# TensorE multiplies the identity with itself 3, 2, 9 and 5 times in four waits ahead of the last MLP

## The chip, the cores and the metric

The kernel runs on all eight cores of one Trainium2 chip, two dies of four cores. Each core has four of the 32 sequences and the whole set of weights, and no core talks to another. The metric is the device time in microseconds of the slowest core, from start to end of one execution. A profiled execution also gives each core's span, from its first to its last instruction, which is a little shorter than the time.

Engines are named as in the profile: PE is TensorE's products, PEld its weight loads, DVE is VectorE, ACT is ScalarE, POOL is GpSimd, SP issues most of the DMAs. The granted clock (PEclk) is the share of TensorE's full clock that it was given; it has two levels here, 1.00 and 0.50.

## The reference, cut to what matters

Four layers are run one after the other on 32 sequences of 64 tokens with 256 features: a 1x1-convolution attention, a decoder layer with two cross attentions and an MLP, a grouped-query attention with a layer norm, and a layer of latents that attend over context and latents. The change stands near the end of the last one, which computes

```
attn_out = attn_out @ out_w + out_b + residual
out = rmsnorm(attn_out, postnorm_w)
out = gelu(out @ mlp_w1 + mlp_b1) @ mlp_w2 + mlp_b2
return out + residual
```

All of it is float32. The identity products of the change are not part of this and are read by nothing.

## The kernel before, in words

A core holds 256 token rows as two pairs of 128 (PAIRS is 2) and splits 256 features into two halves (KT is 2). Every engine has its own program, written out by hand in `phase_first` (layers one and two) and `phase_last_layers` (layers three and four); the order of the calls at the end of the PE program is the order in which PE works, and semaphores tie the engines together. PE executes in that order, so an instruction that waits holds all behind it.

The last attention is worked in four units, numbered 4 to 7, one for each sequence. For unit 7 PE turns the eight 128x128 blocks of exponentials (`turn`, L1131), ACT and DVE copy the turned blocks out of PSUM (L1327, L1442), and PE multiplies them with values and ones in narrow pieces of 32 columns (`latent_context`, L1212 and L1217). `open_result` (L1231) then opens the sums of the final product with the bias, from a single row of ones. DVE inverts and divides (L1404, L1410), and `latent_outputs(1)`, the output projection of the second pair, runs at L1086.

What follows is a chain through four engines: `add_latent` on DVE (L1447) adds the residual, `add_squares` on ACT (L1345) sums the squares, `scale_rms` on POOL (L1057, L1059) makes the root, `scale_output` on DVE (L1451) scales. `turn_outputs(p)` on PE (L1236) turns the scaled rows of pair p; the first pair's are ready early and are turned right behind `latent_outputs(1)`, the second's wait for that chain. ACT and DVE split the turned rows into a high and a low part (L1378, L1495), for the float32 precision of the MLP is had from three rounded products each.

`hidden` (L1254) is the first half of the MLP: 48 products of 256 columns. After every twelve, ACT applies gelu twice (L1382) and DVE makes the high and low parts (L1500, L1502). `result` (L1270) is the second half, 48 products of 256 columns. DVE adds the residual (L1506) and SP stores.

Identity products exist in the kernel already: at its start, PE multiplies the identity with itself 17 times before the first data have come, and four times more later (`keep_busy` in `phase_first`, L549). Each float32 product of this kind has two MATMUL records in the trace.

Of the kernel before, what the change touches and what calls it, by code (L numbers as in the profile page):

```python
# [13 lines left out]
CORES, BATCHES, T, D, P = 8, 32, 64, 256, 128  # L14
NB = BATCHES // CORES
PAIRS = NB * T // P
# [9 lines left out]
BANK, PSUM_BANKS = 512, 8  # L26
# [117 lines left out]
def split_products(lhs_hi, lhs_lo, rhs_hi, rhs_lo):  # L144

    return [(lhs_hi, rhs_hi), (lhs_hi, rhs_lo), (lhs_lo, rhs_hi)]
# [21 lines left out]
def wait_block(engine, G, n):  # L168

    v = SPLIT_BY_VECTOR[n]  # L170
    engine.wait_ge(G.low_by_vector if v else G.low_by_pool, lows_before(n, v))
# [802 lines left out]
def phase_last_layers(nc, G, g, w, out):  # L974

    CHUNKS, TILES, ROWS, BY_ACT = 8, 4, 32, (0, 1, NB)
    with Mem(nc, "last", G.psum) as m:
        one = m.sb("one", [1, P])
        feat_f = m.sb("feat_f", [P, KT, TOK])
# [12 lines left out]
        banks = [m.ps(f"bank{n}") for n in range(PSUM_BANKS)]  # L992
# [24 lines left out]
        def place(unit):  # L1017

            return unit // 2 % PAIRS, unit % 2, unit % NB

        def copies_by_dve(unit):

            return sum(1 for n in range(unit + 1) if n not in BY_ACT)
# [4 lines left out]
        with nc.Block() as block:  # L1028
# [54 lines left out]
            def _(pe):  # L1083
                def accumulate(out, products):
                    for n, (a, b) in enumerate(products):
                        mm = pe.matmul(out, a, b, start=(n == 0), stop=(n == len(products) - 1))  # L1086
                    return mm
# [32 lines left out]
                def turn(unit):  # L1120

                    pe.wait_ge(exp_done, unit + 1)
                    if unit in (0, NB):
                        pe.wait_ge(shifted, unit + 2)
                    before = unit - 2 if unit < NB else unit - 1
                    if 2 <= unit < 2 * NB - 1:
                        pe.wait_ge(pt_act, before + 1)
                        if copies_by_dve(before):
                            pe.wait_ge(pt_dve, copies_by_dve(before))
                    for j in range(CHUNKS):  # L1130
                        mm = pe.transpose(t_ps[unit][:, j, :], soft[:, unit % NB, j * P:(j + 1) * P], G.ident[:, :])  # L1131
                    mm.then_inc(t_psum, 1)

                def wait_context(unit):
                    pe.wait_ge(pt_act, unit + 1)
                    if copies_by_dve(unit):
                        pe.wait_ge(pt_dve, copies_by_dve(unit))
                    if unit in (0, NB + 2):
                        pe.wait_ge(shifted, unit + (NB if not unit else 2))
# [66 lines left out]
                def latent_context(unit):  # L1206
                    p, b, half = place(unit)
                    wait_context(unit)
                    for c in range(2):
                        for e in range(2):  # L1210
                            for i in range(TILES):
                                pe.matmul(c_ps[unit][ROWS * i:ROWS * (i + 1), c, :], G.v3_bd[:, p, b, TILES * c + i, 2 * e:2 * e + 2, :].rearrange("p x d -> p (x d)"),  # L1212
                                          pt[:, half, 2 * i + c, e * T:(e + 1) * T], start=(e == 0), stop=(e == 1))
                    for c in range(2):
                        for e in range(2):
                            for i in range(TILES):
                                mm = pe.matmul(sum_ps[unit][ROWS * i:ROWS * (i + 1), c, :], G.ones3[:, 2 * p + b, 2 * e:2 * e + 2, :].rearrange("p x d -> p (x d)"),  # L1217
                                               pt[:, half, 2 * i + c, e * T:(e + 1) * T], start=(e == 0), stop=(e == 1))
                    mm.then_inc(c_psum, 1)

                def latent_outputs(p):
                    pe.wait_ge(divided, PAIRS + p + 1)
                    accumulate(o_ps[PAIRS + p], [(ot[:, PAIRS + p, c, :], w.wo[:, c, :]) for c in range(2)]).then_inc(o_psum, 1)

                def open_result():

                    pe.wait_ge(one_made, 1)
                    pe.wait_ge(pt_act, 2 * NB)
                    pe.wait_ge(pt_dve, copies_by_dve(2 * NB - 1))
                    for p in range(PAIRS):  # L1230
                        pe.matmul(result_ps[p], one[:, :], w.b2_row[:, :], start=True, stop=False)  # L1231

                def turn_outputs(p):
                    pe.wait_ge(rms_done, p + 1)
                    for k in range(KT):
                        mm = pe.transpose(r_ps[p][k], rms_out[:, p, k * P:(k + 1) * P], G.ident[:, :])  # L1236
                    mm.then_inc(r_psum, 1)

                def halves(n, c):
                    n += len(BLOCKS)  # L1240
                    return (t[:, n % RING, :].rearrange("p (k c) -> p k c", c=c) for t in (G.w_hi, G.w_lo))

                def hidden():

                    pe.wait_ge(feat_ready, KT * PAIRS)
                    for j in range(2):
                        wait_block(pe, G, len(BLOCKS) + j)
                        hi, lo = halves(j, BLOCK // KT)
                        for u in range(2):
                            for i in range(2):  # L1250
                                at = slice((2 * u + i) * P, (2 * u + i + 1) * P)
                                for k in range(KT):
                                    for t, (a, x) in enumerate(split_products(hi[:, k, at], lo[:, k, at], feat_hi[:, k, :], feat_lo[:, k, :])):
                                        mm = pe.matmul(hid_ps[2 * j + u][:, i * TOK:(i + 1) * TOK], a, x, start=(k == 0 and t == 0),  # L1254
                                                       stop=(k == KT - 1 and t == 2))
                            mm.then_inc(hid_psum, 1)

                def result():
                    for j in range(2):
                        wait_block(pe, G, len(BLOCKS) + 2 + j)  # L1260
                        hi, lo = halves(2 + j, D)
                        tiles = [(f, p) for f in range(FT // 2) for p in range(PAIRS)]
                        if j:

                            tiles.sort(key=lambda t: t[1])
                        for f, p in tiles:
                            n = j * FT // 2 + f
                            pe.wait_ge(act_ready, n // 2 + 1)
                            for t, (x, a) in enumerate(split_products(act_hi[:, n, pair_tokens(p)], act_lo[:, n, pair_tokens(p)], hi[:, f, :], lo[:, f, :])):
                                mm = pe.matmul(result_ps[p], x, a, start=False, stop=(n == FT - 1 and t == 2))  # L1270
                            if n == FT - 1:
                                mm.then_inc(result_psum, 1)
# [31 lines left out]
                latent_outputs(0)  # L1304
                latent_context(6)
                turn(7)
                latent_context(7)
                open_result()
                latent_outputs(1)
                for p in range(PAIRS):  # L1310
                    turn_outputs(p)
                hidden()
                result()

# [308 lines left out]
```

## Time and profile before

| | us |
|---|---|
| median of 3 runs | 245.8 (245.2 to 265.77) |
| profiled execution, its own time | 243.57 |
| span of its slowest core (core 2) | 241.9 |
| spans of the eight cores | 238.6 to 241.9 |
| PE busy on core 2 | 218.4, 90% |
| DVE, ACT, POOL busy on core 2 | 145.3, 130.7, 115.4 |

Read the span first, then which engine is busy in which stretch: PE is busy for most of the span but its records overlap and are not PE at its peak. The profiled execution took 2.2 us less than the median of the runs, and 1.7 us of its time lie outside the span. The row of granted clocks on the page, in 40 slices of 6.05 us, is at its top save in three slices: one at 199.6 us and two at 217.7 and 223.8 us, of which the last two belong to the stretch that the change touches.

### The profile page before, as it was taken

To read this page: it belongs to the slowest core of one execution; us is meant where nothing else is said; L and a number is where in the kernel's file an instruction comes from. 1 tells how busy PE (TensorE), PEld (TensorE's weight loads), DVE (VectorE), ACT (ScalarE), POOL (GpSimd) and SP (SyncE) were. 2 spreads that over 40 slices of the span, in tenths; PEclk is the share of its full clock that TensorE was granted. 3 is DMA by queue.
4 is the path that set the end of the run, shared out by engine and by line. 5 is a ranking of instruction groups with operands and counts; after the bars stand their busy time and mean duration, and the time that the engine had idled before them with its cause. 6 is when DMAs were issued, how large, how long until landed. Compare 5 with 4: busy or idle time off the path is not lost. (4 is left out here: it accounts for less than half of the span.)

```text
span 241.9 us, 5216 instructions; the slowest of 8 cores (238.6 to 241.9 us)
## 1 busy us (share of the span) xinstructions
PE 218.4 (90%) x2102; PEld 193.6 (80%) x2102; DVE 145.3 (60%) x292; ACT 130.7 (54%) x245; POOL 115.4 (48%) x84
## 2 busy tenths in 40 slices
PE   7799999989999999999999997998859898676895
PEld 7599787979999998798989996787637586563794
DVE  1699655546773727746787824262595869963261
ACT  2389675567583674566555655784374035521440
POOL 4267999536447259952854657320900277011000
PEclk9999999999999999999999999999997999996599
DMA  6996866498996235552442223000000000000001
GB/s 146 278 334 232 282 200 204 133 285 274 216 230 233 81 89 173 173 176 90 104 159 89 88 89 87 0 3 0 1 0 3 0 3 0 8 3 0 0 3 43
DMA packets 9599, 27.30 MB, mean 113 GB/s; under 512 B 1667, under 2 KB 2917, under 8 KB 9318
## 3 DMA queue, kind: packets, MB, share of 16 engines
q1 hardware_dynamic: 9142, 26.34, 36.8%
q10 hardware_dynamic: 432, 0.61, 0.9%
q8 instruction: 17, 0.28, 0.5%
q14 instruction: 8, 0.07, 0.1%
HBM read 26.67 MB, written 0.28 MB: 111 GB/s over the span
## 5 line engine op out<-in xcount | busy, mean ns | idle before, releaser
L319 POOL TENSOR_TENSOR g_w_lo<-g_w_raw,g_w_hi 128x1024 fp32r<-128x1024 f32 x35 | 83.0, 2389 | 50.5 <-ACT g_w_hi L610 50.5
L610 ACT ACTIVATE g_w_hi<-g_w_raw 128x1024 fp32r<-128x1024 f32 x40 | 41.5, 1061 | 4.2 <-DMA g_w_raw<-in_stream 2.1
L411 PE MATMUL psum<-g_w_hi,first_ot_hi 128*128 128x256 f32 x80 | 23.4, 292 | 0.0
L411 PE MATMUL psum<-g_w_hi,first_ot_lo 128*128 128x256 f32 x80 | 22.6, 282 | 0.0
L411 PE MATMUL psum<-g_w_lo,first_ot_hi 128*128 128x256 f32 x80 | 22.5, 282 | 0.0
L877 DVE SCALAR_TENSOR_TENSOR first_ot_lo<-psum,g_cols,first_ot_hi 128x256 fp32r<-128x256 f32 x32 | 13.4, 476 | 7.7 <-ACT first_ot_hi L729 7.7
L634 ACT ACTIVATE first_q_sb<-psum,g_cols 128x256 f32<-128x256 f32 x32 | 13.2, 474 | 8.9 <-PE psum L381 8.9
L381 PE MATMUL psum<-first_feat_hi,g_w_hi 128*128 128x256 f32 x80 | 16.7, 290 | 0.5 <-ACT first_act_raw L644 0.5
L381 PE MATMUL psum<-first_feat_hi,g_w_lo 128*128 128x256 f32 x80 | 16.0, 281 | 0.0
L381 PE MATMUL psum<-first_feat_lo,g_w_hi 128*128 128x256 f32 x80 | 15.9, 280 | 0.0
L479 PE MATMUL psum<-first_pt,g_values_place 128*128 128x128 f32 x128 | 15.9, 277 | 0.0
L729 ACT ACTIVATE first_ot_hi<-psum,g_cols 128x256 fp32r<-128x256 f32 x32 | 13.1, 484 | 4.9 <-PE psum L479 4.8
L479 PEld LDWEIGHTS psum<-first_pt,g_values_place 128*128 128x128 f32 x128 | 14.9, 192 | 0.8 <-issue 0.7
L809 DVE TENSOR_SCALAR g_keys_place<-psum,g_cols 128x128 f32<-128x128 f32 x32 | 9.0, 344 | 10.8 <-PE psum L381 10.8
L411 PEld LDWEIGHTS psum<-g_w_hi,first_ot_hi 128*128 128x128 f32 x80 | 15.1, 189 | 0.2
L411 PEld LDWEIGHTS psum<-g_w_lo,first_ot_hi 128*128 128x128 f32 x80 | 15.1, 189 | 0.0
L411 PEld LDWEIGHTS psum<-g_w_hi,first_ot_lo 128*128 128x128 f32 x80 | 15.1, 188 | 0.0
L846 DVE TENSOR_TENSOR g_values_place<-psum,first_v_spread 128x512 f32<-128x512 f32 x16 | 11.0, 688 | 6.4 <-PE psum L394 6.3
L381 PEld LDWEIGHTS psum<-first_feat_hi,g_w_hi 128*128 128x128 f32 x80 | 12.3, 188 | 1.5 <-issue 1.0
L394 PE MATMUL psum<-g_w_hi,first_ctx_hi 128*128 128x512 f32 x32 | 13.2, 414 | 0.2 <-DVE g_values_place L846 0.2
L712 ACT ACTIVATE psum<-psum 128x520 f32<-128x520 f32 x8 | 4.7, 588 | 16.0 <-DVE psum L861 16.0
L381 PE MATMUL psum<-first_ctx_hi,g_w_hi 128*128 128x256 f32 x64 | 13.3, 290 | 0.0
(219 smaller groups left out, 552.1 us busy)
## 6 DMA issues: line engine op xcount, KB each, us to landing
g_w_raw<-in_stream SPq DMA_DIRECT2D x40, 512.0 KB, 4.8
first_v_spread<-v_rows SPq DMA_DIRECT2D x2, 1024.0 KB, 6.6
g_wq<-in_wq SPq DMA_DIRECT2D x2, 256.0 KB
g_wo<-in_wo SPq DMA_DIRECT2D x2, 256.0 KB
first_ctx_tok<-in_ctx_tok ACTq DMA_DIRECT2D x1, 256.0 KB, 4.4
g_x_res<-in_x_tok SPq DMA_DIRECT2D x1, 256.0 KB, 4.3
g_ctx_f<-in_ctx_f ACTq DMA_DIRECT2D x1, 256.0 KB, 6.6
first_w<-in_w SPq DMA_DIRECT2D x1, 256.0 KB, 6.4
```

What stands on the lines that cost most here:

```text
L319: pool.tensor_tensor(lo, G.w_raw[:, n % RAW_RING, :], hi.bitcast(F32), ALU.subtract).then_inc(G.low_by_pool, 1)
L381: mm = pe.matmul(fill_ps[f % 2][:, i * TOK:(i + 1) * TOK], w, x, start=(t == 0), stop=(t == 3 * KT - 1))
L394: mm = pe.matmul(fill_ps[f % 2], x, w, start=(k == 0 and t == 0), stop=(k == KT - 1 and t == 2))
L411: mm = pe.matmul(o_ps[:, p, :], x, w, start=False, stop=final)
L479: mm = pe.matmul(c_ps[:, h, :, u, :], v_sb[:, g, u, h * K1:(h + 1) * K1], pt[:, n % 2, h, u, :, :].rearrange("p r t -> p (r t)"), start=Tr ...
L610: act.activation(halves(n)[0], G.w_raw[:, n % RAW_RING, :], ACT.Copy).then_inc(G.w_high, 1)
L634: last = act.activation(q_sb[:, n % 2, h, :], fill_ps[f % 2][:, i * TOK:(i + 1) * TOK], ACT.Identity, bias=col(G, "bq", a * H1 + HG * g + h))
L712: act.activation(s_two, s_two, ACT.Exp, scale=q_scale).then_inc(exp_done, 1)
L729: last = act.activation(ot_hi[:, j % 2, h, :], c_ps[:, h, :, :, :].rearrange("p r u t -> p (r u t)"), ACT.Identity, bias=col(G, "bias_v", ...
L809: last = dve.tensor_scalar(turned_batches(k_sb[:, h, :, 0:T])[:, u], fill_ps[f % 2][:, at:at + P].rearrange("p (r t) -> p r t", t=T), col( ...
L846: dve.tensor_tensor(v_sb[:, n, p, :], fill_ps[f % 2], v_spread[:, n * HG * K1:(n + 1) * HG * K1], ALU.add).then_inc(fill_moved[f % 2], 1)
L877: last = dve.scalar_tensor_tensor(ot_lo[:, j % 2, h, :], c_ps[:, h, :, :, :].rearrange("p r u t -> p (r u t)"), col(G, "bias_v", a * H1 + ...
```

## The change

PE gets a function that multiplies the identity (128x128, float32) with itself a given number of times into the first 128 columns of a PSUM bank, opening the sum anew each time. It waits for nothing, signals nothing, and nobody reads what it writes. It is called in four places: 3 times between the turning and the context of unit 7, and 2 times between `open_result` and `latent_outputs(1)`, both into bank 3; 9 times after the first pair's rows are turned and 5 times after the second's, both into bank 7, which `hidden` overwrites later.

```diff
+    BUSY_BANK, KEPT_BUSY = 3, (9, 5)
...
+                def keep_busy(bank, count):
+
+                    for _ in range(count):
+                        pe.matmul(banks[bank][:, 0:P], G.ident[:, :], G.ident[:, :], start=True, stop=True)
...
                 turn(7)
+                keep_busy(BUSY_BANK, 3)
                 latent_context(7)
                 open_result()
+                keep_busy(BUSY_BANK, 2)
                 latent_outputs(1)
-                for p in range(PAIRS):
+                for p, count in enumerate(KEPT_BUSY):
                     turn_outputs(p)
+                    keep_busy(PSUM_BANKS - 1, count)
                 hidden()
                 result()
```

## Rows read from the trace of the kernel before

**Rows 1.** Spans and mean granted clock of two cores.

```profile
core 2: 241.9 us, clock 0.972
...
core 7: 240.6 us, clock 0.986
```

**Rows 2.** Chain that ended last, core 2: start us, us, what.

```profile
225.37 7.94 PE psum L1254 x48
233.31 5.77 PE psum L1270 x48
```

**Rows 3.** Stretches of core 2: length, then PE, PEld, DVE, ACT, POOL busy, granted clock, DMA.

```profile
216.00:219.30 3.30, 2.16 (x68) 1.63 (x68) 2.17 (x4) 0.43 (x1) 0.00 (x0) 1.00 0.02 5
219.30:221.20 1.90, 1.90 (x5) 1.44 (x6) 0.00 (x0) 0.00 (x0) 0.00 (x0) 0.55 0.00 0
...
225.37:229.70 4.33, 4.33 (x20) 4.33 (x21) 0.45 (x2) 1.71 (x3) 0.00 (x0) 0.50 0.00 0
```

**Rows 4.** Timeline of PE on core 2: start us, us, instructions, [idle before <-releaser].

```profile
214.71 1.09 PE L1131 MATMUL psum<-g_ident,last_soft 128*128 128x128 f32 x8
...
216.67 0.65 PE L1212 MATMUL psum<-last_pt,g_keys_place 128*32 128x64 f32 x32 [0.87 <-DVE last_pt L1442]
...
217.71 1.13 PE L1231 MATMUL psum<-g_b_row,last_one 1*128 1x256 f32 x4
219.30 1.92 PE L1086 MATMUL psum<-g_wo,last_ot 128*128 128x256 f32 x4 [0.47 <-DVE last_ot L1410]
221.02 0.63 PE L1236 MATMUL psum<-g_ident,last_rms_out 128*128 128x128 f32 x2
223.58 0.69 PE L1236 MATMUL psum<-g_ident,last_rms_out 128*128 128x128 f32 x2 [1.93 <-DVE last_rms_out L1451]
225.37 0.58 PE L1254 MATMUL psum<-last_feat_hi,g_w_hi 128*128 128x256 f32 x1 [1.10 <-DVE last_feat_lo L1495]
```

**Rows 5.** Stretches of core 7, columns as in rows 3.

```profile
218.90:220.90 2.00, 1.53 (x7) 0.96 (x6) 0.74 (x3) 0.00 (x0) 0.00 (x0) 1.00 0.00 0
...
224.60:227.90 3.30, 3.30 (x15) 3.30 (x16) 0.00 (x0) 1.19 (x2) 0.00 (x0) 0.50 0.00 0
```

**Rows 6.** Timeline of PE on core 7.

```profile
216.93 0.65 PE L1212 MATMUL psum<-last_pt,g_keys_place 128*32 128x64 f32 x32 [0.87 <-DVE last_pt L1442]
219.56 1.13 PE L1086 MATMUL psum<-g_wo,last_ot 128*128 128x256 f32 x4 [0.47 <-DVE last_ot L1410]
220.53 0.38 PE L1236 MATMUL psum<-g_ident,last_rms_out 128*128 128x128 f32 x2
223.05 0.44 PE L1236 MATMUL psum<-g_ident,last_rms_out 128*128 128x128 f32 x2 [2.14 <-DVE last_rms_out L1451]
224.59 0.58 PE L1254 MATMUL psum<-last_feat_hi,g_w_hi 128*128 128x256 f32 x1 [1.10 <-DVE last_feat_lo L1495]
```

**Rows 7.** Core 2, identity products: L549 (ns min/median/max, first and last start), then timeline.

```profile
L549 PE MATMUL psum<-g_ident x42: 275/275/582, 1.5 to 8.7; 128*128 128x128 f32 x42
...
1.52 1.86 PE L549 MATMUL psum<-g_ident 128*128 128x128 f32 x7 [1.52 <-POOL g_ident L304]
...
5.80 1.17 PE L549 MATMUL psum<-g_ident 128*128 128x128 f32 x9
```

**Rows 8.** Timeline of core 2: two products of the MLP, seventeen apart.

```profile
225.75 0.42 PE L1254 MATMUL psum<-last_feat_lo,g_w_hi 128*128 128x256 f32 x1
...
229.38 0.41 PE L1254 MATMUL psum<-last_feat_hi,g_w_hi 128*128 128x256 f32 x1
```

**Rows 9.** Timeline of core 2: gelu, its table, and the split.

```profile
224.95 1.28 ACT L1382 ACT_TABLE_LOAD   x1
...
230.47 0.84 ACT L1382 ACTIVATE last_act_raw<-psum,g_cols 128x256 f32<-128x256 f32 x2 [1.29 <-PE psum L1254]
...
231.34 0.43 DVE L1500 CAST last_act_hi<-last_act_raw 128x512 fp32r<-128x512 f32 x1 [0.97 <-ACT last_act_raw L1382]
...
231.80 0.69 DVE L1502 TENSOR_TENSOR last_act_lo<-last_act_raw,last_act_hi 128x512 fp32r<-128x512 f32 x1
```

## The prediction

> **What bounds the kernel now.** First the spans: the time is that of the slowest core, here core 2 with 241.9 us; core 7 ended at 240.6 with a higher mean clock [rows 1]. Then the chain of waits: on core 2 it ends in the two halves of the last MLP, 48 products at L1254 and 48 at L1270, both of 256 columns. They took 7.94 and 5.77 us [rows 2]. As many products of the same shape should take the same time, so about 2 us are lost in the first half, and the granted clock tells where: core 2 has its full clock, 2.4 GHz, until the output projection at 219.30, a clock of 0.55 on the mean in the 1.90 us of that projection, and 0.50, the lower level of 1.2 GHz, in the first 4.33 us of L1254, in which 20 products ran [rows 3].
>
> The timeline says what PE did before that fall: eight transposes, a wait of 0.87 us, narrow products of 32 columns, products of a single row, a wait of 0.47 us, and only then products that fill the array [rows 4]. Core 7 did the same work in the same order, but there the projection at 219.56 ran at the full clock, in 1.13 us against 1.92 [rows 4 to 6]. Its clock was still at 1.00 up to 220.90; it was at the lower level in the 3.30 us from 224.60, in which 15 products of L1254 ran [rows 5], so it fell around the wait of 2.14 us for the second pair's scaled rows or the one of 1.10 us behind it [rows 6]. Which core falls early is not told by the program, so I expect that it differs between executions; with eight cores, the slowest is likely one that falls early.
>
> **The price of the lower clock.** Seventeen products of L1254 further on, 225.75 has become 229.38, so one takes 0.2135 us at the lower level [rows 8]; L1270 gives 5.77 / 48 = 0.120 at the full one [rows 2]. Each product at the lower level costs 0.0935 us more.
> - Core 2, ahead of the MLP: from the projection to the first product of L1254 it took 225.37 - 219.30 = 6.07 us [rows 4]; core 7, at the full clock up to its long wait at least, took 224.59 - 219.56 = 5.03 [rows 6]. Loss: 1.04.
> - Core 2, in the MLP: 20 x 0.0935 = 1.9. Together 2.9; with the full clock it would end at 239.0.
> - Core 7, in the MLP alone: 15 x 0.0935 = 1.4; it would end at 239.2. It is the later one because its stretch begins later (L1212 at 216.93 against 216.67 [rows 4, 6]), so it sets the end.
>
> **What the change adds.** 19 identity products, 38 records, on PE's queue alone: no wait, no semaphore, no DMA, no other engine. Price of one record: at the kernel's start, where PE does nothing but these, seven records span 1.86 us, (1.86 - 0.58) / 6 = 0.213 from start to start at first, and later nine span 1.17, (1.17 - 0.275) / 8 = 0.112 [rows 7]. So one product costs 0.224 us at the full clock and 0.427 at the lower. Since PE works in order, each group must fit into its wait, or what stands behind it comes late:
> - 3 products, 0.67 us, between turning and context of unit 7. The eight transposes start at 214.71 and their last result is there at 215.80; the context waits until 216.67, which is 0.87 [rows 4]. It fits with 0.2 to spare.
> - 2 products, 0.45 us, in the 0.47 us ahead of the projection [rows 4]. Between 0, if they start while the last one-row product still drains, and 0.15 us late, if they do not. I take 0, as records overlap in every group above.
> - 9 products, 2.02 us, in the 2.14 us ahead of the second pair's transposes [rows 6]. They fit with 0.1 to spare; that wait ends with a chain over DVE, ACT and POOL that no identity product touches.
> - 5 products, 1.12 us, in the 1.10 us ahead of L1254 [rows 6]: 0 if they overlap the transposes' drain, 0.15 late otherwise. I take 0.
>
> Lateness in all: 0 to 0.3 us. If the clock holds, nothing else is on the path. What they buy is the granted clock: the record spacing at the start fell from 0.213 to 0.112 while PE had only identity products to do [rows 7], so such products do raise it in this very kernel, though they multiply mostly zeros. I take it that what raises it also keeps it up.
>
> Here a rule speaks against the two small groups. In the 3.30 us before core 2's fall PE was recorded busy for 2.16, and no wait was above 0.87 [rows 3, 4]. The Trainium skill (TensorE: Matmul & The Clock Gate, section Why this matters for your kernels) puts a fall in mid-kernel down to long idle gaps between bursts of products. By that rule the 3 and the 2 would change nothing and the early fall would stay, which is the second case below; the trace disagrees as far as it goes, for core 2 fell ahead of its long gap.
>
> **Who is late next.** Twelve products of L1254 at the full clock take 12 x 0.120 = 1.44 us. For them ACT takes 0.84 and DVE 0.43 + 0.69 = 1.12 [rows 9], so neither becomes the bound. The table of gelu, 1.28 us from 224.95, is loaded at 226.23 [rows 9]; the first twelve products, started at 225.37 [rows 4], would end at 226.8 at the earliest. The cover is 0.6 us, so I cost it at nothing.
>
> **The sum.** Slowest core before 241.9, after 239.2 (core 7): 2.7 us less. The profiled execution took 243.57, hence 240.9 for one like it. The median of the runs shown, 245.8, stands 2.2 above that execution; with the same gain it becomes 243.1 us, 1.1% less.
>
> **The rivals.**
> 1. *The clock holds on all cores* (forecast): 243.1. For it: [rows 7], and the groups fill most of every wait. Its own range: the lateness takes 0.3 off the gain; upwards, a core may fall early and find its clock again late, 1.04 + 28 x 0.0935 = 3.7 us (28 products is a guess, by 8 more than core 2's). With the runs' own spread (from 245.2) that is 241.5 to 243.6. Chance 0.78.
> 2. *The early fall comes anyway, and identity products at the lower clock stand in the way*: slower than before. Place: the 9 and the 5, behind a projection already at 0.5. On core 2 the first pair's transposes start at 221.02 [rows 4]; two at 0.213 and 18 records at 0.213 end at 225.28, where the second pair's were due at 223.58: 1.7 late. Two transposes and 10 records more end at 227.84, where L1254 was due at 225.37: 2.5 late. If the MLP then still starts at the lower level, span 244.4 and 248.3 in the median's terms; if the identity products have raised the clock by then, as at the start, 1.9 comes back and it is 246.4. It decides from the point where a core has fallen before its projection. Against it: five products that fill the array now stand just ahead of that point. Chance 0.10.
> 3. *The early fall is averted, the late one is not*: core 2 keeps the 1.04 and ends at 240.9; core 7 loses its 1.4 as before and its 5 identity products take 2.13 in place of 1.12, about 1.0 late, 241.6. That is 244.8 to 245.5. For it: 2.14 and 1.10 us of waiting, with little but one group in each. Chance 0.08.
> 4. *Nothing happens*, the clock being set by something other than PE's work, or another engine taking over in the MLP: 245.8. [Rows 5 and 9] speak against both. Chance 0.04.
>
> **How the numbers follow.** The likeliest case gives 243.1. The range reaches from its lower end, 241.5, to 245.8, which takes in the third and fourth cases and leaves out the second. What a measurement of this kernel can tell from no change is about 2%, 4.9 us. No case reaches that on either side: faster needs a loss of the slowest core almost twice that of core 2; slower would need 250.7, above the upper end of the second case by 2.4. I give 0.03 to each for what differs from one execution to the next, and 0.94 to within 2%.
>
> **What would show it.** In the profile after: a granted clock of 1.00 on every core from the turning of unit 7 to the end; L1086's last four records in 1.13 us on all of them; L1254 in about 5.8 us, as L1270; a stretch from projection to L1254 near 5.0; identity records 0.112 apart. Wrong would be a clock of 0.50 in any of these stretches on the core that ends last, or waits of 0 ahead of the second transposes and L1254 with those starting later than the chain allows.

## The result, and the profile after

The changed kernel takes 241.95 us (median of 6 runs, 241.42 to 242.29), against 246.08 for the kernel before beside it: a ratio of 0.9859 with a 95% interval of 0.9821 to 0.9898. The ratio leaves out executions in a slower state of the chip, such as one of 265.77 us of the kernel before, and by it 3.5 us are gained, where the medians differ by 4.1. The forecast was 243.1 within 241.5 to 245.8, and "within 2%". The profiled execution took 242.29 us, 1.6 of them outside the span.

The page of its slowest core, core 1: the span and the row of granted clocks in 40 slices.

```profile
span 240.7 us, 5292 instructions; the slowest of 8 cores (237.3 to 240.7 us)
...
PEclk9999999999999999999999999999997999999999
```

Of the three slices below the top, the two in the last tenth of the span are gone; the one in layer three is still there. The chain that ended last, core 1 (start us, us, what; compare [rows 2]):

```profile
221.37 0.97 PE psum L1087 x4
...
225.13 1.12 PE psum L1229 x10
226.24 5.95 PE psum L1260 x48
232.19 5.71 PE psum L1276 x48
```

Lines have moved by one to nine: L1260 and L1276 were L1254 and L1270, L1087 was L1086, L1229 is the identity product. In the chain the first half of the MLP has come down from 7.94 to 5.95 us, and now takes about as long as the second, 5.71. Stretches of core 1 (length, then PE, PEld, DVE, ACT, POOL busy, granted clock, DMA), from the context of unit 7 to the end of L1260:

```profile
218.50:221.20 2.70, 2.63 (x72) 2.15 (x73) 1.57 (x3) 0.00 (x0) 0.00 (x0) 1.00 0.03 6
221.20:222.40 1.20, 1.20 (x9) 1.05 (x8) 0.03 (x1) 0.00 (x0) 0.00 (x0) 1.00 0.00 0
222.40:224.70 2.30, 2.17 (x21) 1.98 (x19) 0.81 (x3) 1.02 (x4) 0.74 (x2) 1.00 0.00 0
224.70:226.20 1.50, 1.50 (x12) 1.35 (x12) 1.06 (x4) 1.02 (x3) 0.00 (x0) 1.00 0.00 0
226.20:232.00 5.80, 5.80 (x49) 5.77 (x49) 2.56 (x5) 3.41 (x7) 0.00 (x0) 1.00 0.01 3
```

The clock stands at 1.00 in all five, where core 2 had 0.55 and 0.50 [rows 3]. The timeline of PE on the same core (start us, us, instructions, idle before) shows how the groups lie in their waits; [rows 4, 6] answer to it:

```profile
218.57 0.65 PE L1213 MATMUL psum<-last_pt,g_keys_place 128*32 128x64 f32 x32 [0.20 <-DVE last_pt L1451]
...
220.66 0.71 PE L1229 MATMUL psum<-g_ident 128*128 128x128 f32 x4
221.21 1.13 PE L1087 MATMUL psum<-g_wo,last_ot 128*128 128x256 f32 x4
222.17 0.38 PE L1242 MATMUL psum<-g_ident,last_rms_out 128*128 128x128 f32 x2
222.39 2.17 PE L1229 MATMUL psum<-g_ident 128*128 128x128 f32 x18
224.69 0.44 PE L1242 MATMUL psum<-g_ident,last_rms_out 128*128 128x128 f32 x2
224.96 1.28 PE L1229 MATMUL psum<-g_ident 128*128 128x128 f32 x10
226.23 0.39 PE L1260 MATMUL psum<-last_feat_hi,g_w_hi 128*128 128x256 f32 x1
```

From L1087 to L1260 it is 5.02 us, as on core 7 before (5.03, [rows 6]), and the same 5.02 or 5.03 on all eight cores; L1260, from its first product to the first of L1276, takes 5.80 or 5.81 on all eight (before, 7.78 on core 2 by the same measure). So the groups cost nothing on the path, not even those of 2 and 5, for which 0.15 us each had been left open.

### The profile page after: what moved, and what is told of

It is laid out like the page before. It is cut to its first block and busy times, and to the rows that moved or that the text cites. A ratio compares the mean times of both kernels' runs of the same rounds, so it can differ in the third digit from the quotient of the medians.

```text
span 240.7 us, 5292 instructions; the slowest of 8 cores (237.3 to 240.7 us)
## 1 busy us (share of the span) xinstructions
PE 220.2 (91%) x2140; PEld 196.3 (82%) x2140; DVE 145.9 (61%) x292; ACT 130.8 (54%) x245; POOL 115.5 (48%) x84
## 5 line engine op out<-in xcount | busy, mean ns | idle before, releaser
L319 POOL TENSOR_TENSOR g_w_lo<-g_w_raw,g_w_hi 128x1024 fp32r<-128x1024 f32 x35 | 84.0, 2417 | 51.0 <-ACT g_w_hi L610 51.0
```

Of the source, the lines that this page charges most:

```text
L319: pool.tensor_tensor(lo, G.w_raw[:, n % RAW_RING, :], hi.bitcast(F32), ALU.subtract).then_inc(G.low_by_pool, 1)
```

## The experiments

All ratios are to the kernel before, run beside each kernel on the same chip; the edits shown are to the changed kernel, and lines between them are left out. The time that L1254 or L1260 takes is counted from its first product to the first of the second half, and a core is said to fall when its granted clock goes from 1.00 to 0.50. Two readings are used throughout: the profiled execution, and the mean granted clock that every execution lists for every core. One short fall gives 0.993, be it in layer three (core 1 of the changed kernel) or near the end (cores 4 and 6 of the kernel before), so a core below 0.99 has fallen twice or for long; counts of such cores are lower bounds for the falls near the end, and only the profiled execution says where a core fell.

### Short groups alone, long groups alone

```diff
+    BUSY_BANK, KEPT_BUSY = 3, (0, 0)     # short only: 3, 2, 0, 0
...
+                keep_busy(BUSY_BANK, 0)              # long only: 0, 0, 9, 5
```

> Only the groups of 3 and 2; the 9 and the 5 are left out. Theory A (identity products keep the granted clock up, each group where it stands): no core falls before its last output projection, so L1086's last four records take 1.13 us on all cores, but cores still fall in the long wait behind it, and 13 to 28 products of L1254 run at 0.2135 us in place of 0.120: 1.2 to 2.6 us of the 3.5 us gain are missing on the slowest core, so ratio to the kernel before 0.990 to 0.998. Rival B (only long idle gaps bring the clock down, the short groups do nothing): the early falls stay, ratio 1.00. Rival C (the gain is not the clock's): nothing to say on which cores fall.

Measured 1.001 (0.9978 to 1.0041). No core of the profiled execution fell ahead of its projection: L1087's four records take 1.12 or 1.13 us on all eight, where four of eight were slow before. So the short groups do avert the early fall, against rival B. They gain nothing all the same, and the expected ratio was too low: the interval only touches its upper end. Stretches of core 1, its slowest:

```profile
221.20:223.90 2.70, 1.37 (x8) 0.96 (x6) 0.42 (x1) 1.02 (x4) 0.38 (x2) 1.00 0.00 0
223.90:226.24 2.34, 0.44 (x3) 0.20 (x3) 1.48 (x5) 1.05 (x3) 0.36 (x1) 0.84 0.00 0
226.24:232.30 6.06, 6.06 (x28) 6.06 (x29) 1.12 (x2) 2.23 (x5) 0.00 (x0) 0.50 0.00 0
```

The core now falls at about 225.5, in the last wait ahead of L1260, and stays at the lower level for 28 products, so that L1260 takes 8.50 us; the four cores that fell early in the kernel before took 7.55 to 7.93, since they were back sooner. From the projection to the second half that is 5.02 + 8.50 = 13.52 us against 13.77 to 13.85: nearly all that is saved ahead of the MLP is lost inside it. Over 10 executions, 71 of 80 cores were below 0.99, as against 200 of 232 of the kernel before beside them.

> Only the groups of 9 and 5; the 3 and the 2 are left out. Theory A: some cores of an execution fall before or in the last output projection, as in the kernel before, and there the 9 and the 5 run at 0.427 us each and stand in the way: on such a core L1254 starts 0.6 to 2.5 us later than in the kernel before; the slowest core decides, ratio 0.995 to 1.01. Cores that did not fall there keep the full clock to the end. Rival B: the long wait is what matters, so this equals the changed kernel, ratio 0.985 to 0.988.

Measured 0.9962 (0.9917 to 1.0007), theory A's ratio, not rival B's 0.985 to 0.988. Three of eight cores fell early, and 19 of 80 over 10 executions were below 0.99. But the price on such a core was put too high. Core 1 of the profiled execution, its stretches and a part of its timeline:

```profile
221.50:225.10 3.60, 3.60 (x13) 3.12 (x14) 0.42 (x1) 1.02 (x4) 0.51 (x2) 0.53 0.00 0
225.10:227.85 2.75, 2.75 (x26) 2.57 (x24) 1.48 (x5) 1.06 (x3) 0.23 (x1) 1.00 0.00 0
```
```profile
221.50 1.91 PE L1087 MATMUL psum<-g_wo,last_ot 128*128 128x256 f32 x4 [0.47 <-DVE last_ot L1419]
...
223.64 2.88 PE L1229 MATMUL psum<-g_ident 128*128 128x128 f32 x18
...
227.84 0.39 PE L1260 MATMUL psum<-last_feat_hi,g_w_hi 128*128 128x256 f32 x1
```

The nine identity products begin at the lower level, and the full one is back at about 225.1, while they run; on core 2 before it was still at the lower one at 229.70 [rows 3]. On the three cores L1260 starts 6.33 or 6.34 us behind the projection, against 5.85 to 6.22 on the four fallen cores before, 0.1 to 0.5 later. It then runs at the full clock throughout, in 5.80 or 5.81 us, so that the second half starts 12.14 us behind the projection in place of 13.77 to 13.85: a fallen core ends earlier with the long groups than without them. A core that did not fall needs 10.82 (5.02 + 5.80), 1.3 less, which fits a ratio above that of the changed kernel.

### What holds the clock: PE's time, or work of the whole array

```diff
-                        pe.matmul(banks[bank][:, 0:P], G.ident[:, :], G.ident[:, :], start=True, stop=True)
+                        pe.matmul(banks[bank][:, 0:P], one[:, :], w.b2_row[:, 0:P], start=True, stop=True)
...
+                pe.wait_ge(one_made, 1)
```

> All four groups with the same counts, columns and records, but each product contracts a single row (a row of ones with 128 columns of the bias) in place of 128: PE is occupied just as long, nearly all of the array is idle. Theory A, with the addition that the array's work and not PE's occupied time holds the clock: falls as in the kernel before, and the groups at the lower clock then stand in the way, ratio 1.00 to 1.01. Rival B (idle gaps): the gaps are filled as in the changed kernel, clock held, ratio 0.986.

Measured 1.0073 (1.003 to 1.0117): slower than before. The timeline of core 3, its slowest:

```profile
219.31 0.60 PE L1229 MATMUL psum<-g_b_row,last_one 1*128 1x128 f32 x4
219.94 1.89 PE L1087 MATMUL psum<-g_wo,last_ot 128*128 128x256 f32 x4
...
222.19 4.20 PE L1229 MATMUL psum<-g_b_row,last_one 1*128 1x128 f32 x18
226.33 0.69 PE L1242 MATMUL psum<-g_ident,last_rms_out 128*128 128x128 f32 x2
226.94 2.50 PE L1229 MATMUL psum<-g_b_row,last_one 1*128 1x128 f32 x10
229.37 0.58 PE L1260 MATMUL psum<-last_feat_hi,g_w_hi 128*128 128x256 f32 x1
```

Stretches of the same core, from the context of unit 7 to L1260:

```profile
217.31:219.90 2.59, 2.58 (x72) 2.20 (x72) 1.50 (x3) 0.00 (x0) 0.00 (x0) 1.00 0.02 6
219.90:222.10 2.20, 2.17 (x7) 1.44 (x6) 0.23 (x1) 0.00 (x0) 0.00 (x0) 0.56 0.00 0
222.10:229.37 7.27, 7.27 (x31) 6.40 (x30) 1.68 (x6) 2.93 (x7) 0.74 (x2) 0.50 0.00 0
```

PE is recorded busy for nearly all of it, and yet the core fell in the projection and stays down: 9.43 us from L1087 to L1260 in place of 5.02. Four of the eight cores fell like this in the projection, as in the kernel before, and the other four behind it; 55 of 56 cores were below 0.99. In these places a PE that is occupied with one row of the array does not keep its clock; rival B is refuted. This is also the slower case of the prediction in pure form, with groups that stand in the way at 0.23 to 0.24 us a record.

```diff
-                    for _ in range(count):
-                        pe.matmul(banks[bank][:, 0:P], G.ident[:, :], G.ident[:, :], start=True, stop=True)
+                    for _ in range(2 * count):
+                        pe.transpose(banks[bank][:, 0:P], G.ident[:, :], G.ident[:, :])
```

> Each identity product (two records) replaced by two turnings of the identity, as the kernel turns its own data: as many records, as long, of the whole array, in the transpose form. Theory A as amended by the one-row run (work of the whole array holds the clock): held as in the changed kernel, ratio 0.984 to 0.990. Rival D: turnings don't count for the clock as products do, as the Trainium skill (TensorE: Matmul & The Clock Gate, Part 4: PE-mode transpose) has it; then as in the one-row run, cores fall in the projection or behind it and the groups stand in the way, ratio 1.00 to 1.01.

Measured 0.988 (0.9842 to 0.9917), and no core of 48 below 0.99: in the same places, turnings of a whole 128x128 block hold the clock as products do. Core 0, from the context of unit 7 through the projection and the group of 18 turnings:

```profile
216.73:219.36 2.63, 2.63 (x73) 2.02 (x73) 1.50 (x3) 0.00 (x0) 0.00 (x0) 1.00 0.03 6
219.36:222.80 3.44, 3.31 (x26) 2.92 (x24) 0.78 (x3) 1.02 (x4) 0.74 (x2) 1.00 0.00 0
```

The Trainium skill (TensorE: Matmul & The Clock Gate, Part 4: PE-mode transpose) says of turnings that they do not count as a busy TensorE in the same way; here the measurement differs and decides.

### The price of the products when no wait hides them

```diff
+    BUSY_BANK, KEPT_BUSY = 3, (18, 10)
...
+                keep_busy(BUSY_BANK, 6)
...
+                keep_busy(BUSY_BANK, 4)
```

> Counts doubled to 6, 4, 18 and 10. Theory A: clock 1.00 on every core from the turning of unit 7 to the end, and PE itself now comes late: 38 records more at 0.112 us are 4.3 us, of which the waits still left in the changed kernel (0.20, 0.1, 0.32 and 0.18 us ahead of L1213, L1087, L1242 and L1260) hide 0.8: 3.5 us later than the changed kernel, ratio to before 0.998 to 1.002. If identity products cost nothing on the path: ratio 0.986 as with the single counts.

Measured 1.004 (0.9997 to 1.0083). Core 0's timeline:

```profile
219.77 1.03 PE L1087 MATMUL psum<-g_wo,last_ot 128*128 128x256 f32 x4
...
220.85 4.18 PE L1229 MATMUL psum<-g_ident 128*128 128x128 f32 x36
224.87 0.38 PE L1242 MATMUL psum<-g_ident,last_rms_out 128*128 128x128 f32 x2
225.09 2.40 PE L1229 MATMUL psum<-g_ident 128*128 128x128 f32 x20
227.24 0.37 PE L1260 MATMUL psum<-last_feat_hi,g_w_hi 128*128 128x256 f32 x1
```

36 records from 220.85 to 224.87 are 0.112 us each, the price of [rows 7]. The stretch from L1087 to L1260 takes 7.47 or 7.48 us in place of 5.02 on all eight cores. The clock stands at 1.00 there on all of them and nothing is gained from it any more: PE itself has become late. Over the executions, 4 of 72 cores were below 0.99, where the changed kernel has none; where they fell is not known, as none of them was profiled.

### Which of the groups are needed

```diff
+    BUSY_BANK, KEPT_BUSY = 3, (9, 0)     # no five
```
```diff
-                keep_busy(BUSY_BANK, 2)              # no two
```
```diff
-                keep_busy(BUSY_BANK, 3)              # no three
```
```diff
+    BUSY_BANK, KEPT_BUSY = 3, (4, 0)     # four of nine, no five
```

> The changed kernel without its last group (3, 2, 9, 0). Theory A: the clock is held through the long wait; in the 1.10 us ahead of L1254 some cores may still fall, and those then lose at most 1.4 us of 15 products, ratio 0.986 to 0.991. If every group is needed: cores fall as in the run with the short groups alone, ratio 0.995 to 1.00.

Measured 0.9908 (0.9872 to 0.9945); no core of 48 below 0.99, 25 at 1.00, and none of the eight profiled ones fell near the end. The 9 carry the clock through the 1.10 us ahead of the MLP too. The interval overlaps that of the changed kernel beside it (0.9835 to 0.9911), so the 5 are not shown to be worth anything.

> The changed kernel without the group of 2 (3, 0, 9, 5). Without 3 and 2 together, 19 of 80 cores fell in the projection (mean clock below 0.99). Theory A: the waits left are 0.20 and 0.47 us, full-size work is rarer just ahead of the projection, so fewer cores fall than with both left out, but not none: 2 to 12 in 100, ratio 0.986 to 0.993. If the 3 alone does it: none below 0.99, ratio 0.984 to 0.989.

Measured 0.9909 (0.9876 to 0.9943); 4 cores of 48 below 0.99, 14 at 1.00. Two of the eight profiled cores fell early in spite of the 3; core 2, in the context of unit 7 and in the projection:

```profile
214.17:216.80 2.63, 2.16 (x68) 1.60 (x69) 1.50 (x3) 0.00 (x0) 0.00 (x0) 1.00 0.02 6
216.80:218.80 2.00, 2.00 (x6) 1.54 (x7) 0.05 (x1) 0.00 (x0) 0.00 (x0) 0.55 0.00 0
```

> The changed kernel without the group of 3 (0, 2, 9, 5). Same reasoning: 2 to 12 cores in 100 below a mean clock of 0.99, ratio 0.986 to 0.993. If the 2 alone does it: none, ratio 0.984 to 0.989.

Measured 0.987 (0.9839 to 0.9902); none of 48 below 0.99, 23 at 1.00 (the changed kernel: none and 55 of 96), and none of the eight profiled cores fell near the end. Some falls were expected and none was seen: so far as these cores show, the 2 alone avert the early fall and the 3 are not needed. The intervals of the two runs, without the 2 and without the 3, overlap; only the clocks tell them apart, and none against 4 of 48 is a hint rather than a proof.

> The changed kernel with 4 in place of 9 and none in place of 5 (3, 2, 4, 0). Theory A: PE waits some 1.4 us ahead of the second pair's turning and 1.1 us ahead of L1254, about twice what it waits with 9 and 0; between none (as with 9 and 0) and nearly all cores (as with 0 and 0, where 71 of 80 were below 0.99) fall: 20 to 60 in 100, ratio 0.992 to 1.000. If the number of products hardly matters as long as the wait is broken: none, ratio 0.986 to 0.991.

Measured 0.9931 (0.9903 to 0.9959); 26 of 96 cores below 0.99, and three of the eight profiled ones fell in the wait ahead of L1260. How much of the long wait is filled matters: with 0, 4 and 9 products, and none of the 5, 71 of 80, 26 of 96 and 0 of 48 cores are below 0.99.

### The changed kernel again, and the fall that is left

> The changed kernel once more, beside the next three on one chip. Theory A: clock at 1.00 from the turning of unit 7 to the end on all cores, ratio to before 0.982 to 0.990 as in its first runs.

Measured 0.9873 (0.9835 to 0.9911), 241.47 us; no core of 48 below 0.99, 31 of them at 1.00. In the profile one core fell, and it did so where the kernel before also fell, in layer three. In the changed kernel's first profile, core 1 falls there and core 7 does not; the turning of unit 2 and the next projection on both, core 1 first:

```profile
183.72 1.91 PE L1132 MATMUL psum<-g_ident,last_soft 128*128 128x128 f32 x8 [2.06 <-ACT last_soft L1328]
...
191.00 1.13 PE L1087 MATMUL psum<-g_wo,last_ot 128*128 128x256 f32 x4 [0.67 <-DVE last_ot L1419]
```
```profile
183.60 1.09 PE L1132 MATMUL psum<-g_ident,last_soft 128*128 128x128 f32 x8 [2.06 <-ACT last_soft L1328]
...
189.27 1.13 PE L1087 MATMUL psum<-g_wo,last_ot 128*128 128x256 f32 x4 [0.67 <-DVE last_ot L1419]
```

7.28 us against 5.67: the fall costs 1.6.

```diff
                 turn(1)
+                pe.wait_ge(pt_act, 1)
+                keep_busy(0, 8)
                 turn(2)
```

> The changed kernel with one more group: 8 identity products between the turning of units 1 and 2 in layer three, after the wait for the copy of unit 0 that the turning of unit 2 has anyway. In the changed kernel five cores of eight fall to 0.5 in that wait of 2.06 us and need 7.28 us from the turning of unit 2 to the projection at L1087, three do not and need 5.67. Theory A: no core falls there, all need 5.7; the slowest core gains up to 1.6 us against the changed kernel, ratio to before 0.978 to 0.983. Rival: the fall there has another cause than PE's work; then the ratio is that of the changed kernel, 0.986, or the turning of unit 2 comes up to 0.3 us late.

Measured 0.9833 (0.9787 to 0.988), 240.27 us. Spans and mean clocks of a fastest core and of its slowest:

```profile
core 2: 236.6 us, clock 1.000
core 3: 237.6 us, clock 1.000
```

All eight are at 1.000 and within 1.0 us of one another, where the changed kernel's spread over 3.4. On core 3 the eight products fill the wait, and the way from the turning to the projection is 5.68 us:

```profile
180.24 2.05 PE L1229 MATMUL psum<-g_ident 128*128 128x128 f32 x16
182.21 1.09 PE L1132 MATMUL psum<-g_ident,last_soft 128*128 128x128 f32 x8
...
187.89 1.13 PE L1087 MATMUL psum<-g_wo,last_ot 128*128 128x256 f32 x4 [0.66 <-DVE last_ot L1421]
```

> The kernel with the fifth group (8 identity products between the turning of units 1 and 2) once more. Theory A: no core below a mean clock of 0.99 in any execution, nearly all at 1.00, ratio to before 0.979 to 0.987. If its first ratio was luck: 0.986 to 0.990, like the changed kernel.

Measured 0.9825 (0.9791 to 0.9859), 240.38 us. Over both runs none of 96 cores was below 0.99 and 88 were at 1.00. Its medians are 1.1 to 1.7 us below the changed kernel's two, but where the two ran beside each other the intervals overlap (0.9787 to 0.988 and 0.9835 to 0.9911), so that it beats the changed kernel is likely, not settled.

## Why the prediction was right, and where it was off

- **The clock as the bound, and its price.** Right: the first half of the MLP came down from 7.94 us on core 2 to 5.95 in the chain, and the way from the projection to it from 6.07 to 5.02.
- **That identity products keep the clock.** Right: none of the 16 profiled cores fell near the end, and none of 96 was below 0.99 in 12 executions. The argument was only half of one: "what raises it also keeps it up" left open whether it is PE's occupied time. The one-row run shows it is not, and the turnings show that it need not be products.
- **The fit of the groups.** Right, and the open 0 to 0.3 us came out as 0. The price of a record, 0.112, was met in the doubled run.
- **The sum.** Smaller than measured: 2.7 us were forecast, 3.5 and 3.1 measured in the two comparisons. Both intervals contain 2.7, a ratio of 0.989, so the shortfall is not clear of the noise. If it is real, the term to doubt is the choice of core 7 as the new end, with a loss of only 1.4, taken from one execution and carried over to the median. Within that execution the choice was right, since core 7 came latest of all eight to this stretch; but a late fall can cost more than its 1.4, as core 1 beside it shows, which fell ahead of L1254 too and needed 8.49 us for it, 2.7 more than with the full clock. Which core falls, and how late each comes to this stretch, differ from one to the next: in the changed kernel's profile the context of unit 7 begins at 218.57 on core 1, later than the 216.93 that had been taken for the latest, and that core ends at 240.7, not 239.2. Of 29 executions of the kernel before that were compared in the first set of experiments, 24 had a slowest core with a mean clock of 0.979 or less: the end is mostly set by a core that lost much, as core 2 did (2.9), and that would be what the change gives back. This account of the difference was not tested. Apart from that, one bound does not add up: the 243.6 that ends the first case's own range, where 0.3 of lateness gives 243.4.
- **The slower case.** Its mechanism is real (one-row run), but its price for identity products was wrong. By the prediction a fallen core is 2.5 us later at the MLP and ends 0.6 to 2.5 later than before; with the long groups alone it was 0.1 to 0.5 later at L1260 and 1.6 to 1.7 earlier at the second half, because the clock is back at the top while the products stand in the way.
- **The third case**, a late fall that stays, is what the short groups alone give; with four products in place of nine, and none of the five, it came on three of the eight profiled cores. The prediction left open which of the two waits it belongs to. On core 7 before the clock stood at 1.00 until 224.4, so the fall came in the second, of 1.10 us; yet the nine products in the first were enough to avert it (the run without the five).
- **The rule on idle gaps** (the Trainium skill, TensorE: Matmul & The Clock Gate, section Why this matters for your kernels). By it the group of 2 would do nothing. Without it two of eight profiled cores fell early, without both short groups three, with it alone none: the measurement decides against the rule as a full account, though with the long wait left open (short groups alone) all eight cores did fall behind it.
- **What was not seen.** The first of the three low slices in the row of clocks was shown and passed over, and given a wrong place: it begins at 30 x 6.05 = 181.5 us, not at 199.6. It holds the fall in layer three, worth 1.6 us on a core that has it, and this now helps to set the end: in both profiles of the changed kernel the slowest core had it, and in all 12 executions the slowest core had a mean clock of 0.991 or 0.993, never 1.000.

## What to carry to other kernels

Read the granted clock beside every stretch of a PE-bound tail; where it falls, compare equal work at both levels, and look at what PE does ahead of the fall, not only at how long it waits. A wait can be filled with products that nothing reads, of the whole array, as many as fit by their measured spacing. Not every wait needs it: here leaving out the five, or the three, cost nothing that could be shown (both at once was not tried). But one wait too many left open can undo what the others save, and more than fits comes late by its price. Take the gain from what the slowest core typically loses over several executions, not from the order of the cores in one.

## What the runs showed of the hardware that was not expected

- A late fall can cost nearly as much as an early one, since a core that falls early is also back earlier: 7.55 to 7.93 us for L1254 against 8.50, and from the projection to the second half 13.77 to 13.85 against 13.52, where 10.82 is the time at the full clock.
- Products of one row left the clock to fall though PE was recorded busy for 2.58 of the 2.59 us ahead of the projection (core 3 of that run), while turnings of whole blocks held it (no core of 48 below 0.99). An identity, mostly zeros, is enough for that.
- Two products just ahead of the projection seem to do what three products 3.1 us earlier did not: none of eight profiled cores fell early against two, none of 48 was below 0.99 against four. The counts are small.
